# Local attention's query-key projection in eight units by halves of heads, and a normalisation by halves of tokens

## What was changed

A unit is now one token tile and four heads: its 512 columns hold the queries and the keys of these heads. Units 0 to 3 are the first four heads, units 4 to 7 the last four. Pair 0 needs only units 0 to 3, and pair 2 the others. The second score step of pair 0 uses its own banks. The stream is transposed and copied by halves of the tokens; the second norm works by halves too. The hidden features (682) lie in six tiles of 114 rows (the last 112) instead of five of 128 and one of 42.

The second norm on VectorE, inside its loop over the two halves n:

```diff
+                    for t in (2 * n, 2 * n + 1):
+                        e.bn_stats(stats[:, t, 0, :], x_res[:, t, :]).then_inc(s_vec, own_step())
...
+                    e.wait_ge(s_rstd, at(i, s_rstd, n + 1))
+                    for t in (2 * n, 2 * n + 1):
+                        e.scalar_tensor_tensor(x_ffn[:, t, :], x_ffn[:, t, :], rstd[:, t:t + 1], mod_row[:, 1, :],
+                                               ALU.mult, ALU.add).then_inc(s_xf, 1)
```

A unit on TensorE, VectorE (its rotation and scaling) and ScalarE (its squares):

```diff
+                    def project_unit(unit):
+
+                        t, a = unit % NT, unit // NT
+                        if unit in (0, 2):
+                            e.wait_ge(s_sT, at(i, s_sT, (2 * l + unit // 2 + 1) * KD))
+                        for k in range(KD):
+                            ins = e.matmul(bank[UNIT_BANK[unit]][:, :], hT[:, k, t * P:(t + 1) * P],
+                                           wqkv2[:, k, 0:2 * INNER].rearrange("p (n a c) -> p a n c", n=2, a=2)[:, a, :, :],
+                                           start=(k == 0), stop=(k == KD - 1))
+                        ins.then_inc(s_qk2, 1)
...
+                    def rotated(unit):
+
+                        t, heads = unit % NT, slice((unit // NT) * T // 2, (unit // NT + 1) * T // 2)
+                        e.wait_ge(s_qk2, at(i, s_qk2, l * UNITS + unit + 1))
+                        if unit >= 2:
+                            e.wait_ge(s_vec, at(i, s_vec, sum_done[unit - 2]))
+                        b = bank[UNIT_BANK[unit]]
+                        cos = rot[:, l, 0:4:2, t, :].rearrange("p n (o d) -> p n o d", o=1)
+                        e.tensor_tensor(qk2[:, :, t, heads].rearrange("p n (h d) -> p n h d", h=4),
+                                        b[:, :].rearrange("p (n h d) -> p n h d", n=2, h=4),
+                                        cos.to_broadcast([P, 2, 4, HD2]), ALU.mult)
                         for n in range(2):
...
+                            ins = e.tensor_tensor(rot_s[:, unit % 2, cols].rearrange(to, h=4, a=2),
+                                                  b[:, cols].rearrange(to, h=4, a=2)[:, :, ::-1, :],
+                                                  sin.to_broadcast([P, 4, 2, HD2 // 2]), ALU.mult)
+                        ins.then_inc(s_rt, 1)
+                        e.wait_ge(s_rt, at(i, s_rt, l * UNITS + unit + 1))
+                        e.tensor_tensor(qk2[:, :, t, heads], qk2[:, :, t, heads],
+                                        rot_s[:, unit % 2, :].rearrange("p (n f) -> p n f", n=2), ALU.add).then_inc(s_vec, own_step())
...
+                    def scaled(unit):
...
+                        e.wait_ge(s_rn, at(i, s_rn, l * UNITS + unit + 1))
...
+                        e.scalar_tensor_tensor(dst, r.to_broadcast([P, 2, 4, HD2]), 1e12, dst, ALU.min,
+                                               ALU.mult).then_inc(s_qn, 1)
...
+                    def squares(unit):
...
+                        e.wait_ge(s_rt, at(i, s_rt, l * UNITS + unit + 1))
+                        for h in range(H2):
+                            head = slice(h * HD2, (h + 1) * HD2)
+                            ins = e.activation(sq[:, unit % 2, head], bank[UNIT_BANK[unit]][:, head], ACT.Square,
+                                               accum_out=ssq[:, unit % 4, h:h + 1])
+                        ins.then_inc(s_sq, 1)
```

The new order of a layer on VectorE, up to the first pair's normalised values:

```diff
+                    for unit in range(5):
+                        rotated(unit)
+                        if unit:
+                            scaled(unit - 1)
+                    rotated(5)
+                    scaled(4)
                     low2(0)
                     maxima2(0, 0)
+                    maxima2(0, 1)
+                    rotated(6)
+                    scaled(5)
                     low2(1)
...
+                    rotated(7)
+                    scaled(6)
+                    maxima2(1, 0)
+                    scaled(7)
+                    maxima2(1, 1)
+                    norm2(0, 1, slice(0, T))
```

The new order of a layer on TensorE:

```diff
+                    for unit in range(NT):
+                        if unit == 1:
+                            turn_stream(1)
+                        project_unit(unit)
+                    project_v(0)
+                    project_v(1)
+                    for unit in range(NT, NT + 3):
+                        project_unit(unit)
+                    e.wait_ge(s_sq, at(i, s_sq, l * UNITS + NT))
                     turn_pair(0)
+                    project_unit(2 * NT - 1)
                     scores2(0, 0)
+                    scores2(0, 1)
                     turn_pair(1)
...
+                    project_v(2)
+                    project_v(3)
+                    key_scores2(0, 0)
+                    scores2(1, 0)
+                    key_scores2(0, 1)
+                    scores2(1, 1)
+                    denominators2(0)
+                    values2(0)
+                    turn_pair(2)
+                    key_scores2(1, 0)
```

More of the change, by code:

```diff
@@ L36, in adaln_block @@
     HT = (HID + P - 1) // P
-    HREST = HID - (HT - 1) * P
+    HB = (HID + HT - 1) // HT
+    HREST = HID - (HT - 1) * HB
     QK_SCALE = 8.0
@@ L295, in score_bank, with local_score_bank @@
             return 2 if g == 0 and pair * NT + it in (1, 3, 5) else 0
-        QK_BANK = ((2, 3), (5, 6), (0, 1), (4, 7))
-        V_BANK = (2, 3, 5, 6)
+        UNIT_BANK = (2, 3, 0, 1, 4, 5, 6, 7)
+        V_BANK = (2, 3, 2, 3)
+        UNITS = 2 * NT
+        def local_score_bank(pair, n):
+            return 4 if (pair, n) == (0, 1) else 2
         N_CONST = [0]
@@ L335, in _ @@
                 for half in range(2):
[L336 to L337 removed]
+                    c(b1[0:HB, l, half, 0:HT - 1],
+                      b1_in[l, half * HID:half * HID + (HT - 1) * HB].rearrange("(m p) -> p m", p=HB), thin=True)
                     c(b1[0:HREST, l, half, HT - 1:HT],
[L339 removed]
+                      b1_in[l, half * HID + (HT - 1) * HB:(half + 1) * HID].rearrange("(p m) -> p m", m=1), thin=True)
             for l, w in enumerate((w1, w1_other)):
@@ L456, in _ @@
                         diagonal(diag1[(g * G + h) % 8], neg_max[:, g % 2, h, :]).then_inc(s_d1, 1)
-                e.wait_ge(s_var, at(i, s_var, 1))
-                power(rstd[:, :], small[:, 0, :], NT).then_inc(s_rstd, 1)
+                for n in range(2):
+                    e.wait_ge(s_var, at(i, s_var, n + 1))
+                    power(rstd[:, 2 * n:2 * n + 2], small[:, 0, 2 * n:2 * n + 2], 2).then_inc(s_rstd, 1)
                 e.wait_ge(s_v, at(i, s_v, 2))
@@ L464, in _, with inverse_norm, diagonals2 @@
                 for l in range(DEPTH):
[L465 to L478, removed]
+                    def inverse_norm(unit):
+                        if unit >= 4:
+                            e.wait_ge(s_qn, at(i, s_qn, l * UNITS + unit - 3))
+                        e.wait_ge(s_sq, at(i, s_sq, l * UNITS + unit + 1))
+                        power(rnorm[:, unit % 4, :], ssq[:, unit % 4, :], H2).then_inc(s_rn, 1)
+                    def diagonals2(pair):
+                        for a in range(2):
+                            e.wait_ge(s_m2, at(i, s_m2, l * 2 * H2 + 4 * pair + 2 + a + 1))
+                            if pair >= 2:
+                                e.wait_ge(s_t2, at(i, s_t2, l * H2 + 2 * (pair - 1)))
+                            diagonal(diag[:, (2 * pair + a) % G, :], neg_max2[:, 2 * pair + a, :]).then_inc(s_d2, 1)
+                    for unit in range(6):
+                        inverse_norm(unit)
+                    diagonals2(0)
+                    inverse_norm(6)
+                    inverse_norm(7)
+                    for pair in range(1, 4):
+                        diagonals2(pair)
                     for piece in range(4):
@@ L583, in _ @@
-                    for t in range(NT):
+                    for n in range(2):
+                        e.wait_ge(s_xT, at(i, s_xT, 2 * l + n + 1))
+                        half, to = slice(n * T // 2, (n + 1) * T // 2), slice(n * T // 2 + 1, min((n + 1) * T // 2 + 1, T))
+                        e.activation(hT[:, 0, half], bank[0][:, half], ACT.Copy).then_inc(s_sT, 1)
+                        e.activation(hT[:, 1, to], bank[1][:, to.start - 1:to.stop - 1], ACT.Copy).then_inc(s_sT, 1)
+                    def squares(unit):
+                        if unit >= 2:
+                            e.wait_ge(s_sq, at(i, s_sq, l * UNITS + unit - 1))
+                        if unit >= 4:
+                            e.wait_ge(s_rn, at(i, s_rn, l * UNITS + unit - 3))
+                        e.wait_ge(s_rt, at(i, s_rt, l * UNITS + unit + 1))
[4 more added lines that the diff above has]
+                        ins.then_inc(s_sq, 1)
@@ L599, in exps2, with high_weights @@
                                          ACT.Exp).then_inc(s_e2, 1)
+                    def high_weights(piece):
+                        k, c = piece // 2, slice((piece % 2) * HID, (piece % 2 + 1) * HID)
```

(161 more changed lines are left out.)

120 lines of the change are left out of this document (28 added, 92 removed).

## What the kernel has to compute

```python
def _layer(x, wqkv, qs, ksc, wo, lg, lb, w1, b1, w2, b2):
    h = shift_token(x)                       # second half of the features comes from the token before
    q, k, v = jnp.split(h @ wqkv, 3, axis=-1)        # 8 heads of 64 each
    q = l2norm(q) * qs
    k = l2norm(k) * ksc
    q, k = rotary_xpos(q, k)
    o = local_attention(q, k, v)             # a window of 128 tokens and the one before it
    x = x + o @ wo
    h = layernorm(shift_token(x)) * lg + lb
    a, g = jnp.split(h @ w1 + b1, 2, axis=-1)        # HID = 682 each
    return x + (a * gelu(g)) @ w2 + b2
```

## The kernel as it stood

| | before |
|---|---|
| median of 3 runs | 2646.22 us (2636.69 to 2650.64) |
| profiled execution, its span | 2655.88 us, 2654.0 us |
| TensorE matmuls busy | 2302.0 us (87%) |
| VectorE busy | 1559.4 us (59%) |
| ScalarE busy | 987.1 us (37%) |
| GpSimd busy | 756.5 us (29%) |
| chain that ended last | TensorE 37%, issue 32%, VectorE 18%, GpSimd 8%, ScalarE 3% |

### One profiled run, no edit

The page is one execution under the profiler, slowest core; times in us unless marked ns, Lnnn a source line. Parts: engine busy times, 40 slices in busy tenths (PEclk is TensorE's granted clock), DMA queues, the critical chain, the costliest instruction groups (busy, mean ns, idle before and its releaser), DMA issues.

```text
span 2654.0 us, 39461 instructions
## 1 busy us (share of the span) xinstructions
PE 2302.0 (87%) x13038; PEld 1424.2 (54%) x13038; DVE 1559.4 (59%) x4440; ACT 987.1 (37%) x3452; POOL 756.5 (29%) x622
## 2 busy tenths in 40 slices
PE   4888899798997989879898898988899788997988
PEld 3446564465644646446564565545565465644655
DVE  3556565565555565565664666557665565655655
ACT  0442325434253242532434433443324424254241
POOL 1232223323233232231422423223322322232232
PEclk8899899898998989989899898999999998998989
DMA  5100111001100002001020011100101001110011
GB/s 169 59 14 19 56 38 36 25 9 56 47 27 24 30 35 73 1 24 40 25 73 1 25 40 40 57 1 31 58 17 57 25 9 56 38 36 25 16 49 56
DMA packets 54686, 100.70 MB, mean 38 GB/s; under 512 B 11486, under 2 KB 45232, under 8 KB 52152
## 3 DMA queue, kind: packets, MB, share of 16 engines
q1 hardware_dynamic: 54456, 97.84, 10.9%
HBM read 90.79 MB, written 7.04 MB: 37 GB/s over the span
## 4 chain that ended last, share of the span: by engine, by line
PE 37%; issue 32%; DVE 18%; POOL 8%; ACT 3%; SPq 1%; POOLq 0%; DVEq 0%; DMA 0%; ACTq 0%
PE bank L1359 7%; PE bank L1290 4%; DVE scratch L897 4%; PE bank L1260 4%; PE bank L1377 4%; PE bank L1194 3%; POOL diag L431 3%; PE bank L1303 2%; DVE scratch L863 2%; PE bank L1248 2%; DVE scratch L861 2%; POOL scratch L431 2%; PE bank L1274 2%; POOL rnorm L421 2%; PE bank L1253 2%
## 5 line engine op out<-in xcount | busy, mean ns | idle before, releaser
L431 POOL TENSOR_TENSOR diag<-square,neg_max 128x512 bf16<-128x512 f32 x192 | 195.9, 1042 | 575.7 <-DVE neg_max L887 429.8
L421 POOL TENSOR_TENSOR rnorm<-ssq,half_power 128x8 f32<-128x8 f32 x128 | 236.9, 1864 | 389.0 <-ACT scratch L580 388.6
L780 DVE CUSTOM_DVE_ANT_0 scratch<-bank,near 128x512 f32<-128x512 f32 (+3 forms) x512 | 227.0, 486 | 140.2 <-issue 140.2
L556 ACT ACTIVATE scratch<-bank,key_bias 128x256 f32<-128x256 f32 (+3 forms) x512 | 240.3, 524 | 166.5 <-PE bank L1105 159.9
L897 DVE RECIPROCAL scratch<-bank 128x512 f32<-128x512 f32 (+1 forms) x80 | 217.3, 2716 | 139.2 <-PE bank L1290 139.2
L598 ACT ACTIVATE scratch<-bank 128x512 f32<-128x512 f32 (+1 forms) x256 | 125.3, 541 | 455.4 <-PE bank L1260 455.4
L580 ACT ACTIVATE scratch<-bank 128x64 f32<-128x64 f32 x1024 | 211.7, 264 | 136.9 <-PE bank L1194 81.8
L1194 PE MATMUL bank<-wqkv,hT 128*128 128x512 f32 x512 | 241.1, 632 | 15.1 <-ACT hT L566 15.1
L1359 PE MATMUL bank<-stack,w_high 128*128 128x512 f32 (+1 forms) x768 | 227.4, 412 | 0.0
L580 ACT ACTIVATION_READ_ACCUMULATOR scratch<-bank 128x1 f32 x1024 | 209.1, 249 | 0.0
L1377 PE MATMUL bank<-w,scratch 128*128 128x256 f32 (+1 forms) x768 | 190.4, 394 | 0.0
(11 more groups left out here) (187 smaller groups left out, 4368.6 us busy)
## 6 DMA issues: line engine op xcount, KB each, us to landing
wqkv<-in_L_ffn_wqkv_dram SPq DMA_DIRECT2D x17, 1536.0 KB, 6.5
w<-w_scratch SPq DMA_DIRECT2D x16, 1364.0 KB, 6.0
w<-in_L_ffn_w_dram SPq DMA_DIRECT2D x17, 640.0 KB
wo<-in_L_ffn_wo_dram SPq DMA_DIRECT2D x17, 512.0 KB, 4.0
y<-in_L_attn_x_dram SPq DMA_DIRECT2D x9, 512.0 KB, 4.8
mod_row<-mod_scratch SPq DMA_DIRECT2D x8, 512.0 KB, 4.3
x_res<-in_L_attn_x_dram SPq DMA_DIRECT2D x8, 512.0 KB, 4.0
out_dram<-x_res SPq DMA_DIRECT2D x8, 512.0 KB, 3.3
```

The source lines that it names most:

```text
L421: return e.tensor_tensor(dst, src, half_power[:, 0:width], ALU.pow)
L431: return e.tensor_tensor(dst.rearrange("p (t c) -> p t c", t=NT), square[:, 0:1, :].to_broadcast([P, NT, P]), values.rearrange("p (t o) -> ...
L556: e.activation(probs1[:, kt % 2, 2 * pair + a, 0:w], bank[((2, 3), (4, 7))[unit % 2][a]][:, 0:w], ACT.Exp, scale=SLOPE[h], bias=key_bias[: ...
L780: e.tensor_tensor_reduce(masked1[:, 2 * (it % 2) + a, 0:w], bank[score_bank(g, pair, it) + a][:, 0:w], near[:, NEAR[it]:NEAR[it + 1]], -1. ...
```

## On the chip

Faster: a run takes 5.9% less time than it did.

| | before | after |
|---|---|---|
| median | 2648.04 us (2636.69 to 2650.64, 4 runs) | 2492.06 us (2487.9 to 2493.1, 4 runs) |
| span of the profiled execution | 2654.0 us | 2489.5 us |
| mean granted clock of TensorE in it | 0.930 | 0.965 |

The ratio is 0.9411, with a 95% interval from 0.9383 to 0.9439: the kernel is 156 us faster. The profiled execution of the kernel before ran 8 us longer than that kernel's median, so the two profiles differ by 164.5 us of span.

What follows compares the result with a forecast made beforehand. It took a chain of small steps, not TensorE's work, to bound each layer pass's touched stretch; 8 x (5 + 4 + 5 + 1) = 120 us at most, less 30 us, led to 2556 us, range 2500 to 2640 us.

Steps and rivals of the forecast that it cites:

- The middle of a layer: Between projections and first key scores: filling the 11 us stretch removes 5.1 us of idle TensorE time, once a layer.
- 30 us taken off for the serial chain of a unit and for stalls: Projection units: deduction from the at most 120 us gain, for serial rotation, squares, GpSimd work and scaling, and new-order stalls.
- 3.1 us a unit with two units in flight: Projection units: two overlapping units give about 3.1 us each, more than VectorE's own 2.7 us.
- About 4 us an element from the norm by halves: Layer 0's start: first projection ready when the second half is normalised, put at 493 us instead of 497.4 us.
- About 1 us from layer 1's earlier start: Layer 1's start: beginning with half the tokens moves the first rotation earlier, gaining some 1 us.
- The even hidden tiles change little: Feed-forward hidden tiles: even tiles, like the extra instructions, change little; no size given.
- The way to the slower side: Projection units: without overlap 5.6 us each, eight take 45 us; 3 us lost per layer, about 2695 us; slower: 0.07.

## Review

### Why the prediction was wrong in size

The main cause of the faster time is that the first pair's transposes, scores, maxima and diagonals now run between the projection units. With the same units and the same program of TensorE, but the first pair behind all units on the other engines, the kernel took 2609.2 us instead of 2492.1 us, which is 117 us of the 156 us (107 us when each is compared with the runs of before beside it). The forecast named this mechanism and the direction, but its 2556 us gave 92 us of gain where 156 us were measured, and its range ended 8 us too high. Per element the two profiles differ by 20.6 us: 15.8 us from the first projection to the first key scores in the two layers, 2.2 us on the way into layer 0, 1.1 us at the start of layer 1, and 1.5 us in all the rest. The forecast had 10, 4 and 1 us, and took 30 us off in all, not quite 4 us an element.

- **The middle of a layer: 5.1 us of idle TensorE time a pass, 10 us for the two layers.** This is the first step that failed: the term was mis-sized. From the first projection to the first key scores a pass became 7.8 us (layer 0) and 8.0 us (layer 1) shorter, 15.8 us for the two. The idle time was sized well: in one element it fell by 5.6 and 5.5 us. What was left out is the clock, though the forecast named the granted clock of 0.55 in the stretch that was to be filled. The 76 records there, all but four of them the same, took 26.95 us at a mean clock of 0.85 and take 24.19 us at 1.00 in layer 1, and 28.05 us at 0.85 and 25.77 us at 0.94 in layer 0. The Trainium skill states in "TensorE: Matmul & The Clock Gate", Part 1, that the engine's clock is set by how busy it has been recently; the trace agrees, with the low clock in and behind the stretch in which TensorE was busy for 5.88 of 11 us. Over the run the mean clock rose from 0.930 to 0.965; with two levels, 1.2 and 2.4 GHz, that is 372 us at the lower one before and 174 us after. The 198 us between them can be worth at most 99 us of time (an estimate, at half speed).
- **30 us taken off for the serial chain of a unit and for stalls.** This failed too. The forecast had 3.1 us a unit with two units in flight, although half of the 5.6 us that it gave one unit alone is 2.8 us; the rotations of the first six units follow one another every 2.8 us, hardly more than the 2.7 us that the forecast gave VectorE's own work. The chain is there: with the first pair behind all units the stretch takes 35.5 us in layer 1, more than the 33.1 us of the kernel before. But in the new order TensorE has other work beside the chain and is idle for only 0.66 us of 24.85 us, so nothing of the 30 us was lost ahead of the key scores. Behind them the last two units do cost: there the kernel takes 43.9 and 46.4 us to the end of the attention, and 42.0 and 42.1 us with all units finished before. Next to the 45.2 and 45.8 us of the kernel before, that is no loss of 30 us either.
- **About 4 us an element from the norm by halves, 32 us in all.** The size was somewhat high, the mechanism right: with the norm over all tokens the kernel took 2519.4 us, so the halves give 18 to 27 us. The forecast had the first rotation of layer 0 follow as soon as VectorE ended the second half. It waits 3.14 us more, for a projection that is held up by GpSimd's fill of one column, a wait that the forecast did not have. With that fill moved ahead the kernel took 2463.9 us, so a further 28 us lay there.
- **About 1 us from layer 1's earlier start.** Right: the projections start 1.1 us sooner after the first transposes.
- **The even hidden tiles change little.** Right for the time: with tiles of 128 and 42 rows again it took 2494.3 us. It is not so for the stage: the second multiplication is 1.15 us shorter in each pass, 18 us in all. As much is lost elsewhere, beside more time at the lower clock (174 us with the even tiles, 134 us with the old ones); that the clock is the cause is not shown.
- **The way to the slower side: a unit chain that does not overlap, 5.6 us a unit.** It did not come: units follow one another every 2.8 us.

### What to carry to other kernels

When a change fills a hole in TensorE's work, count the hole and also the work in and behind it at the level the clock would then have: here 5.5 us of idle time brought 8 us. Finer units pay through what the order puts between them; here the units without the first pair between them made the stretch longer (35.5 us, where the kernel before took 33.1 us). When a stage is split so that its first half can start early, look for the small instruction of another engine that still stands behind the second half: one column's fill held back 28 us.

### What was not expected of the hardware

- A short wait can cost more than its length: behind a wait of 2.82 us the next four projection records took 3.52 us, at a mean clock of 0.56, and behind a wait of 0.75 us 1.98 us, at 1.00.
- Around two weight loads of 42 rows among loads of 128 rows the loads stop for 0.33 us ahead and 0.33 us behind, and the multiplication with eight such changes takes 11.90 us where even tiles take 10.75 us; between loads of 114 and 112 rows there is no such stop.
- A stage that is shorter by 18 us in all, on TensorE's own path, left the kernel's time where it was (2494.3 us with the old tiles, 2492.1 us with the even ones).
